# Two input blocks issued from ScalarE's queue, in a fused cross-attention kernel with remade orders

## The chip, the cores and the metric

The kernel runs on the 8 cores of one Trainium2 chip. Each core does the same program on its own share of the rows, with no exchange between cores. The time is the device time of the slowest core, in microseconds. The span of a core is the time from its first to its last instruction in the profile; it is a little shorter than the time.

## The reference

Two attention layers follow each other. All values are float32; `ctx` has 154 rows, `x` has 1024 rows per batch entry (4 entries), and the width is 256.

```python
# layer 0: one head of width 256, residual
q, k, v = x @ Wq, ctx @ Wk, ctx @ Wv
x = softmax(q @ k.T / 16) @ v + x
# layer 1: 16 heads of width 64, causal mask, residual, layer norm
Qh, Kh, Vh = heads(x @ W_Q), heads(ctx @ W_K), heads(ctx @ W_V)
c = softmax(Qh @ Kh.T / 8 + mask) @ Vh
x = layernorm(x + c @ W_O) * gamma + beta
```

## The kernel before

Each core takes one batch entry and every second row of it: 512 rows of x, in four tiles of 128 rows. The 154 context rows are cut into a main part of 128 and a tail of 26.

**Layer 0.** `keys0` multiplies ctx with Wk, `mix` multiplies the result with Wq, and `scores0 t` multiplies row tile t of x with that. So `keys0` needs the block `head` (Wk and ctx), `mix` needs `wq0_s`, tiles 0 and 1 need the first half of `x_halves`, and tiles 2 and 3 its second half. Softmax goes over `max0`, `exp0`, `inverse0` and `norm0`; `turn0` transposes, `y` multiplies with the values, `y_add` adds x, and `y_hi` and `y_lo` split the sum into two parts whose product is more exact. Every other large matrix is split so too: `_hi` is a rounded copy, `_lo` what is left over, and a product is made of three matmuls.

**Layer 1.** `keys g`, `queries p`, `values h` and `values_tail` are the projections; there are 16 steps s (4 head groups by 4 row tiles), each with two halves of `scores`, then `max`, `exp`, `inverse`, `norm`, and `turn`. `attend p` multiplies with the values and `project p t` adds head pair p into the output sum of row tile t. `keep` adds the residual. At the end, `moments`, `deviation`, `rstd`, `centre` and `result` make the layer norm for tiles 0 and 1 together, then for tile 2, then for tile 3.

**What sets the order.** The dictionary `ORDERS` holds one list of steps for each of TensorE, ScalarE, VectorE and GpSimd; each engine runs its list from front to back and waits on semaphores where a step needs another engine's result. `PLACES` says which of the eight PSUM banks a step of TensorE writes to; `free_bank` makes the step wait until the bank's user before it has been read. Some hi and lo copies can stand in the list of any of ScalarE, VectorE and GpSimd. The `norm` of step s may write only into a ring of three buffers, and `exp` of step s waits for `norm` of step s - 3.

**The loads.** All inputs but one lie in one packed array in DRAM. SyncE issues one DMA for each block, in a fixed order without waits: head, wq0, x0, x1, wv0, wk0, wq0_cols, wk1, wv0_cols, wv1_cols, wq1_cols, mask, wo0, wo1, and then the layer norm's factors. Until `head` is there, TensorE repeats a matmul on zeros (`warm`, line 989).

In the profile's names, PE is TensorE's matmul and PEld its weight load, DVE is VectorE, ACT ScalarE, POOL GpSimd, SP SyncE. Buffers that share memory show up under one name: the blocks wk0, wk1, wv0_cols and wv1_cols as `pt_main`, the split copies of W_V as `cT_hi` and `cT_lo`. Buffer numbers are left out, so `wq0_s` is `wq_s` and `wv0_s` is `wv_s`.

Of the kernel before, what the change touches and what calls it, by code (L numbers as in the profile page):

```python
# [10 lines left out]
P = 128  # L11
# [49 lines left out]
    ("scores", 2, 1): "job0", ("scores", 3, 0): "scores0", ("scores", 3, 1): "acc0",
    ("scores", 4, 0): "turned_tail", ("scores", 4, 1): "turned_main", ("scores", 5, 0): "scores1",
    ("scores", 5, 1): "job1", ("scores", 6, 0): "turned_main", ("scores", 6, 1): "acc1",
    ("scores", 7, 0): "turned_tail", ("scores", 7, 1): "job0", ("scores", 8, 0): "turned_main",
    ("scores", 8, 1): "scores0", ("scores", 9, 0): "turned_tail", ("scores", 9, 1): "scores1",
    ("scores0", 0): "scores0", ("scores0", 1): "job1", ("scores0", 2): "job0", ("scores0", 3): "acc1",
    ("tail", 0): "job0", ("tail", 1): "acc1", ("tail", 2): "turned_tail", ("tail", 3): "job1",
    ("tail_last",): "job1", ("turn", 0): "scores0", ("turn", 1): "turned_tail", ("turn", 10): "scores0",
    ("turn", 11): "scores1", ("turn", 12): "turned_main", ("turn", 13): "scores0", ("turn", 14): "job0",
    ("turn", 15): "scores1", ("turn", 2): "scores0", ("turn", 3): "acc1", ("turn", 4): "turned_tail",  # L70
    ("turn", 5): "acc0", ("turn", 6): "scores0", ("turn", 7): "turned_main", ("turn", 8): "job1",
    ("turn", 9): "scores0", ("turn0_main",): "scores1", ("turn0_tail",): "job1", ("values", 0): "turned_main",
    ("values", 1): "turned_tail", ("values0_main",): "turned_tail", ("values0_tail",): "acc0",
    ("values_tail",): "acc1", ("y", 0): "job1", ("y", 1): "scores1",
# [19 lines left out]
        attend_half 6 0, attend_half 7 0, turn 14, project 0 2, project 4 2, turn 15, project 6 1,
        project 3 2, project 7 1, project 6 0, attend_half_tail 6 1, project 7 0, attend_half_tail 7 1,
        attend_half 6 1, attend_half 7 1, keep 3, project 2 3, project 1 3, project 6 2, project 0 3,
        project 7 2, project 6 3, project 5 3, project 3 3, project 4 3, project 7 3""",
    "scalar": """
        keys0_out, mix_out, exp0 0, exp0 1, exp0 2, exp0 3, ctx_hi, values0_hi, turn0_hi, keys_hi 0,
        keys_hi 1, y_hi 0, y_hi 1, keys_hi 2, queries_hi 0, queries_hi 1, keys_twice 1, wv_hi 2,  # L100
        queries_hi 2, exp 0 0, exp 0 1, exp 1 0, exp 1 1, keys_hi 3, exp 2 0, queries_hi 3, exp 2 1,
        exp 3 0, exp 3 1, values_out 0, values_tail_hi, exp 4 0, turned_out 0, exp 4 1, queries_hi 4,
        turned_out 1, exp 5 0, tail_hi 0, values_tail_twice, values_out 1, exp 5 1, exp 6 0, queries_hi 5,
        exp 6 1, exp 7 0, exp 7 1, attend_hi 0, attend_hi 1, turned_out 4, exp 8 0, exp 8 1, turned_out 5,
        queries_hi 6, turned_out 6, exp 9 0, tail_hi 1, keys_twice 3, exp 9 1, queries_hi 7, exp 10 0,
# [1216 lines left out]
```

## Time and profile before

| | us |
|---|---|
| median of 2 runs | 87.42 (87.33 to 87.52) |
| the profiled execution | 87.35 |
| its longest span (core 7) | 85.6 |
| spans of the other cores | 84.4 to 85.5 |
| PE busy on core 7 | 79.5 |
| ACT, DVE, POOL busy on core 7 | 62.7, 65.2, 56.5 |

The profiled execution lies 0.07 under the median, and 1.8 of it lie outside the span. Busy times are sums over the whole span; in the middle of the span ACT, DVE and POOL are nearly as full as PE, and at both ends they are not.

### The profile page before, as it was taken

The page shows a single profiled execution, that of the slowest core. Times are in us where ns is not written, and L with a number is a line of the kernel's source. Part 1 is how long each engine was busy: PE and PEld are TensorE (multiplying, and loading weights), DVE is VectorE, ACT ScalarE, POOL GpSimd, SP SyncE. Part 2 cuts the span into 40 slices and gives each one's busy share as a digit, 9 for nine tenths or more (in the row PEclk, how much of TensorE's full clock was granted, in tenths as well). Part 3 has the DMA queues.
Part 4 walks back from the last instruction along what each step waited for, and adds up shares of the span by engine and source line. Part 5 has one row for each costly group of instructions (what it writes and reads, how often), then busy time and mean ns, then how long its engine had stood idle before and what let it go on. Part 6 is the DMA issues. An engine that isn't in the chain of part 4 may idle for free.

```text
span 85.6 us, 1727 instructions; the slowest of 8 cores (84.4 to 85.6 us)
## 1 busy us (share of the span) xinstructions
PE 79.5 (93%) x548; PEld 66.6 (78%) x548; DVE 65.2 (76%) x157; ACT 62.7 (73%) x212; POOL 56.5 (66%) x78
## 2 busy tenths in 40 slices
PE   5999799799999999999999999999999999999910
PEld 5999559585899788898729998749995696997900
DVE  1012749979899999999999998899995593369990
ACT  6011548936699999999999999998795987944110
POOL 4999001989993999999969899688468339400000
PEclk9999999999999999999999999999999999999995
DMA  1968999999300000000000000000000000000311
GB/s 26 303 157 257 337 306 295 304 359 349 124 0 8 0 0 0 0 8 0 0 4 0 0 8 0 0 0 0 4 0 0 0 8 0 0 0 0 118 66 61
DMA packets 2744, 6.63 MB, mean 78 GB/s; under 512 B 304, under 2 KB 944, under 8 KB 2736
## 3 DMA queue, kind: packets, MB, share of 16 engines
q1 hardware_dynamic: 2736, 6.54, 23.9%
q8 instruction: 4, 0.07, 0.3%
q14 instruction: 4, 0.03, 0.1%
HBM read 6.01 MB, written 0.52 MB: 76 GB/s over the span
## 4 chain that ended last, share of the span: by engine, by line
PE 78%; DMA 8%; DVE 8%; issue 2%; SPq 1%
PE acc L952 10%; DMA x_halves<-packed_dram 8%; PE job L964 5%; PE scores L1150 4%; PE scores L964 4%; PE job L1185 3%; PE turned_tail L976 2%; PE job L969 2%; PE turned_main L952 2%; PE scores L969 2%; PE scores L1185 2%; DVE x_halves L867 2%; PE turned_tail L952 2%; DVE yT L882 2%; DVE stats L856 2%
## 5 line engine op out<-in xcount | busy, mean ns | idle before, releaser
L407 POOL TENSOR_TENSOR probs<-exps,inv_sums 128x512 f32<-128x512 f32 (+1 forms) x32 | 21.6, 698 | 7.4 <-DVE inv_sums L813 7.4
L413 POOL TENSOR_TENSOR wq_lo<-wq_raw,wq_hi 128x512 fp32r<-128x512 f32 x4 | 5.1, 1286 | 6.2 <-DVE wq_hi L751 6.2
L590 ACT ACTIVATE exps<-scores,neg_max 128x154 f32<-128x154 f32 x20 | 7.8, 409 | 0.9 <-DVE neg_max L807 0.8
L952 PE MATMUL acc<-wo_hi,cT_hi 128*128 128x256 f32 x24 | 7.6, 315 | 0.0
L952 PE MATMUL acc<-wo_hi,cT_lo 128*128 128x256 f32 x24 | 6.7, 281 | 0.0
L952 PE MATMUL acc<-wo_lo,cT_hi 128*128 128x256 f32 x24 | 6.7, 279 | 0.0
L413 POOL TENSOR_TENSOR wo_lo<-wo_raw,wo_hi 128x512 fp32r<-128x512 f32 x4 | 5.1, 1282 | 1.1 <-DVE wo_hi L756 1.1
L413 POOL TENSOR_TENSOR cT_lo<-pt_main,cT_hi 128x512 fp32r<-128x512 f32 x4 | 5.6, 1394 | 0.1
L952 PEld LDWEIGHTS acc<-wo_hi,cT_hi 128*128 128x128 f32 x24 | 4.5, 189 | 0.8 <-issue 0.8
L1150 PE MATMUL scores<-ident,probs 128*128 128x128 f32 x32 | 4.9, 275 | 0.0
L989 PE MATMUL scores<-yT 128*128 128x128 f32 x16 | 3.8, 431 | 1.1 <-DVE yT L885 1.1
L807 DVE TENSOR_REDUCE neg_max<-scores 128x2 f32<-128x308 f32 x10 | 4.6, 471 | 0.2
L590 ACT ACTIVATE exps<-turned_main,neg_max 128x154 f32<-128x154 f32 x12 | 4.7, 418 | 0.0
L590 ACT ACTIVATE exps<-job,neg_max 128x154 f32<-128x154 f32 x12 | 4.6, 395 | 0.1
L952 PEld LDWEIGHTS acc<-wo_lo,cT_hi 128*128 128x128 f32 x24 | 4.6, 190 | 0.0
L952 PEld LDWEIGHTS acc<-wo_hi,cT_lo 128*128 128x128 f32 x24 | 4.5, 188 | 0.0
L590 ACT ACTIVATION_READ_ACCUMULATOR exps<-scores,neg_max 128x1 f32 x20 | 4.5, 225 | 0.0
L989 PEld LDWEIGHTS scores<-yT 128*128 128x128 f32 x16 | 3.5, 331 | 1.1 <-DVE yT L885 1.1
L700 DVE TENSOR_SCALAR keys<-turned_main 128x154 f32<-128x154 f32 x1 | 0.3, 319 | 5.0 <-PE turned_main L976 5.0
L696 DVE TENSOR_TENSOR pt_tail<-job,pt_tail 64x256 fp32r<-64x256 f32 (+2 forms) x7 | 3.7, 535 | 0.2
L590 ACT ACTIVATE exps<-turned_tail,neg_max 128x154 f32<-128x154 f32 x10 | 3.9, 402 | 0.1
L590 ACT ACTIVATE exps<-acc,neg_max 128x154 f32<-128x154 f32 x10 | 3.9, 409 | 0.0
(315 smaller groups left out, 297.8 us busy)
## 6 DMA issues: line engine op xcount, KB each, us to landing
pt_main<-packed_dram SPq DMA_DIRECT2D x4, 512.0 KB, 11.0
wq_raw<-packed_dram SPq DMA_DIRECT2D x2, 512.0 KB, 11.1
wo_raw<-packed_dram SPq DMA_DIRECT2D x2, 512.0 KB, 13.9
x_halves<-packed_dram SPq DMA_DIRECT2D x2, 256.0 KB, 6.3
out_dram<-yT SPq DMA_DIRECT2D x4, 128.0 KB, 1.7
head<-packed_dram SPq DMA_DIRECT2D x1, 416.0 KB, 3.4
wq_s<-packed_dram SPq DMA_DIRECT2D x1, 256.0 KB, 4.1
wv_s<-packed_dram SPq DMA_DIRECT2D x1, 256.0 KB, 7.4
```

Of the source, the lines that this page charges most:

```text
L407: last = pool.tensor_tensor(dst, exps[:, s % RING, :, first:first + width], inv_sums[:, t, :].unsqueeze(2).broadcast_to([P, HG, width]), A ...
L413: return pool.tensor_tensor(dst, whole, hi.bitcast(F32), ALU.subtract)
L590: last = act.activation(exps[:, s % RING, h, :], bank_of("scores", s, pair)[:, a * J:(a + 1) * J], ACT.Exp, bias=neg_max[:, t, h:h + 1], a ...
L696: return dve.tensor_tensor(dst, whole, hi.bitcast(F32), ALU.subtract)
L807: dve.tensor_reduce(neg_max[:, t, 2 * pair:2 * pair + 2], two, AX.X, ALU.max, negate=True)\
L856: dve.bn_stats(stats[:, t, :], sums_of(t)).then_inc(stats_ready, 1)
L952: last = pe.matmul(dst, a, b, start=start and k == 0 and m == 0, stop=stop and k == n - 1 and m == 2, skip_group_check=not (start and stop))
L964: pe.matmul(dst, left[k][m], right[k][0], start=k == 0 and m == 0, stop=False, skip_group_check=not stop)
L969: last = pe.matmul(dst, left[k][0], right[k][1], start=False, stop=stop and k == n - 1, skip_group_check=not stop)
L989: pe.matmul(bank_of("warm")[:, 0:P], zeros, zeros, start=True, stop=True)
L1150: last = pe.transpose(bank_of("turn", s)[:, h * P:(h + 1) * P], probs[:, s % RING, h * JM:(h + 1) * JM], ident[:, :])
L1185: last = pe.matmul(rows[a * DK:(a + 1) * DK, :], v_main[:, (HG * g + h) * DK:(HG * g + h + 1) * DK], pt_main[:, g % 2, h, :], start=False, ...
```

## The change

The DMAs of `wq0` and of the second half of x move from SyncE's queue to ScalarE's: they are now ScalarE's first two instructions. SyncE issues the other blocks in the same order as before. `ORDERS` and `PLACES` have been made anew throughout; the steps, their arithmetic and their buffers are the same. Some copies change engine: `wq_hi 1` (the second quarter of W_Q) goes from VectorE to ScalarE, `wq_hi 3` from GpSimd to ScalarE, and a few others trade places.

```diff
+            act.dma_start(flat(wq0_s[:, :, :]), rows_of("wq0")).then_inc(wq0_in, 16)
+            act.dma_start(flat(x_halves[:, 1, :, :]), rows_of("x1")).then_inc(xT_in[1], 16)
             act.wait_ge(zeroed, 3)
...
             block_in(head[:, :], "head", head_in)
-            block_in(flat(wq0_s[:, :, :]), "wq0", wq0_in)
-            for half in range(2):
-                block_in(flat(x_halves[:, half, :, :]), f"x{half}", xT_in[half])
+            block_in(flat(x_halves[:, 0, :, :]), "x0", xT_in[0])
             block_in(flat(wv0_s[:, :, :]), "wv0", wv0_in)
...
-    ("values_tail",): "acc1", ("y", 0): "job1", ("y", 1): "scores1",
+    ("values_tail",): "turned_main", ("y", 0): "scores0", ("y", 1): "acc0",
...
-        turn0 1, turn0 2, turn0 3, keys 0, keys 1, y 0, y 1, keys 2, queries 0, queries 1, scores 0 0,
+        turn0 1, turn0 2, turn0 3, keys 0, y 0, y 1, keys 1, keys 2, queries 0, queries 1, scores 0 0,
```

**The first instructions of SP and ACT.** SP before (head, wq0 under the name wq_s, both halves of x, wv0 under wv_s, wk0 under pt_main):

```order
L357 DMA head<-packed_dram 128x832
L357 DMA wq_s<-packed_dram 128x512
L357 DMA x_halves<-packed_dram 128x512 x2
L357 DMA wv_s<-packed_dram 128x512
L357 DMA pt_main<-packed_dram 128x1024
```

ACT now:

```order
L640 DMA wq0_s<-packed_dram 128x512
L641 DMA x_halves<-packed_dram 128x512
L643 ACT_TABLE_LOAD
L643 ACTIVATE sums0<-eps 128x1 [waits zeroed]
L483 ACTIVATE keys0<-job0 128x154 [waits keys0_ready]
```

Two DMAs that stood second and fourth on SP now stand ahead of ACT's table load.

**VectorE from the last step of layer 0's softmax to the second layer's first keys.** Before (L718 is `norm0`, v0_main_lo and v0_tail are `values0_lo`, q_last0 and pt0_tail `turn0_lo`, L740 `y_add`, yT_lo `y_lo`, L763 `keys_lo`):

```order
L718 TENSOR_SCALAR probs0<-probs0,inv_sums0 128x154
L696 TENSOR_TENSOR v0_main_lo<-turned_tail,v0_main_hi 128x256
L696 TENSOR_TENSOR v0_tail<-acc0,v0_tail 32x256
L751 CAST wq_hi<-wq_raw0 128x2x256 x2
L696 TENSOR_TENSOR q_last0<-scores1,q_last0 128x512
L696 TENSOR_TENSOR pt0_tail<-job1,pt0_tail 32x512
L763 SCALAR_TENSOR_TENSOR keys_lo<-job0,keys_hi 64x2x154 x2
L740 TENSOR_TENSOR yT<-job1,x_halves 128x512
L740 TENSOR_TENSOR yT<-scores1,x_halves 128x512
L696 TENSOR_TENSOR yT_lo<-yT,yT_hi 128x512 x2
L763 SCALAR_TENSOR_TENSOR keys_lo<-scores0,keys_hi 64x2x154 x2
```

Now:

```order
L719 TENSOR_SCALAR probs0<-probs0,inv_sums0 128x154 x2
L752 CAST wq_hi<-wq_raw0 128x2x256
L697 TENSOR_TENSOR v0_main_lo<-job1,v0_main_hi 128x256
L697 TENSOR_TENSOR v0_tail<-job0,v0_tail 32x256
L697 TENSOR_TENSOR q_last0<-acc0,q_last0 128x512
L697 TENSOR_TENSOR pt0_tail<-scores1,pt0_tail 32x512
L741 TENSOR_TENSOR yT<-scores0,x_halves 128x512
L741 TENSOR_TENSOR yT<-acc0,x_halves 128x512
L697 TENSOR_TENSOR yT_lo<-yT,yT_hi 128x512 x2
L764 SCALAR_TENSOR_TENSOR keys_lo<-job0,keys_hi 64x2x154 x2
L764 SCALAR_TENSOR_TENSOR keys_lo<-turned_main,keys_hi 64x2x154 x2
```

One of two wq_hi copies left VectorE and the other moved ahead of `values0_lo`; the first `keys_lo` moved behind the whole of y. `values0_lo`'s second half now reads bank job0, which `keys 0` writes next.

**GpSimd between the first wq_lo and the first norm.** Before (wv_hi and wv_lo lie in cT_hi and cT_lo, beside pt_main; the last two rows are `norm 0`):

```order
L413 TENSOR_TENSOR wq_lo<-wq_raw0,wq_hi 128x2x256 x2
L432 CAST cT_hi<-pt_main 128x2x256
L413 TENSOR_TENSOR ctx_lo<-head,ctx_hi 128x256
L432 CAST cT_hi<-pt_main 128x2x256
L418 CAST wq_hi<-wq_raw1 128x2x256
L413 TENSOR_TENSOR cT_lo<-pt_main,cT_hi 128x2x256
L413 TENSOR_TENSOR wq_lo<-wq_raw1,wq_hi 128x2x256
L413 TENSOR_TENSOR cT_lo<-pt_main,cT_hi 128x2x256
L432 CAST cT_hi<-pt_main 128x2x256
L413 TENSOR_TENSOR cT_lo<-pt_main,cT_hi 128x2x256
L407 TENSOR_TENSOR probs<-exps,inv_sums 128x512
L407 TENSOR_TENSOR probs<-exps,inv_sums 128x4x26
```

Now:

```order
L412 TENSOR_TENSOR ctx_lo<-head,ctx_hi 128x256
L431 CAST cT_hi<-pt_main 128x2x256
L412 TENSOR_TENSOR cT_lo<-pt_main,cT_hi 128x2x256
L431 CAST cT_hi<-pt_main 128x2x256
L417 CAST wq_hi<-wq_raw1 128x2x256
L431 CAST cT_hi<-pt_main 128x2x256
L422 CAST wo_hi<-wo_raw 128x512
L412 TENSOR_TENSOR cT_lo<-pt_main,cT_hi 128x2x256
L456 CAST cT_hi<-qT_hi 128x512
L456 CAST cT_hi<-qT_hi 64x512
L412 TENSOR_TENSOR wq_lo<-wq_raw1,wq_hi 128x2x256
L412 TENSOR_TENSOR cT_lo<-pt_main,cT_hi 128x2x256
```

`ctx_lo` is now the first step behind the two wq_lo, and `wo_hi 0` and `queries_twice 2` (the two L456 rows) stand ahead of `norm 0`, which comes next. On ScalarE, `ctx_hi`, which `ctx_lo` waits for, moved from behind the last `exp0` to behind both `y_hi`.

## Rows read from the trace of the kernel before

**Rows 1.** Spans of two cores, with their mean granted TensorE clock.

```profile
core 5: 85.5 us, clock 1.000
core 7: 85.6 us, clock 0.989
```

**Rows 2.** The page, busy us of each engine, share of the span, instructions.

```profile
PE 79.5 (93%) x548; PEld 66.6 (78%) x548; DVE 65.2 (76%) x157; ACT 62.7 (73%) x212; POOL 56.5 (66%) x78
```

**Rows 3.** DMA issues: size of one, median us from issue to landing.

```profile
head<-packed_dram SPq DMA_DIRECT2D x1, 416.0 KB, 3.4
wq_s<-packed_dram SPq DMA_DIRECT2D x1, 256.0 KB, 4.1
```

**Rows 4.** Timeline of core 7 from 0 to 10 us: start, us, what, [idle before].

```profile
0.74 0.38 SPq L357 DMA_DIRECT2D head<-packed_dram  x1
1.17 0.42 SPq L357 DMA_DIRECT2D wq_s<-packed_dram  x1
...
4.42 0.91 PEld L976 LDWEIGHTS job<-head 128*128 128x128 f32 x4
...
7.56 0.76 PE L1035 MATMUL scores<-mix,x_halves 128*128 128x154 f32 x4
...
9.31 0.79 PE L1035 MATMUL job<-mix,x_halves 128*128 128x154 f32 x4 [0.47 <-DMA x_halves<-packed_dram]
```

**Rows 5.** The same stretch of core 5, the second to fourth score tiles.

```profile
8.99 1.21 PE L1035 MATMUL job<-mix,x_halves 128*128 128x154 f32 x8
```

**Rows 6.** Windows of core 7: busy us by engine, PEclk, DMA share, GB/s.

```profile
2.00:3.00 1.00, 1.00 (x7) 1.00 (x6) 0.00 (x0) 0.22 (x2) 1.00 (x3) 1.00 0.88 336
...
5.00:6.00 1.00, 1.00 (x8) 0.85 (x6) 0.00 (x0) 0.30 (x1) 1.00 (x3) 1.00 0.42 115
```

**Rows 7.** Timeline of core 7, from keys 0 to the first maximum of layer 1.

```profile
13.40 1.09 PEld L976 LDWEIGHTS job<-head,pt_main 128*128 128x128 f32 x8
...
14.05 0.76 DVE L751 CAST wq_hi<-wq_raw 128x512 fp32r<-128x512 f32 x2
...
16.35 0.47 PE L964 MATMUL job<-q_last,v_main_hi 128*128 128x512 f32 x1 [0.58 <-issue]
16.35 0.96 DVE L763 SCALAR_TENSOR_TENSOR keys_lo<-job,keys_hi 64x308 fp32r<-64x308 f32 x2
...
19.08 1.70 DVE L696 TENSOR_TENSOR yT_lo<-yT,yT_hi 128x512 fp32r<-128x512 f32 x2
19.19 0.63 ACT L484 ACTIVATE yT_hi<-yT 128x512 fp32r<-128x512 f32 x1 [0.29 <-DVE yT L740]
...
22.00 0.69 DVE L696 TENSOR_TENSOR qT_lo<-scores,qT_hi 128x512 fp32r<-128x512 f32 x1 [0.34 <-ACT qT_hi L484]
...
24.20 0.48 DVE L804 TENSOR_TENSOR turned_main<-turned_main,mask 128x308 f32<-128x308 f32 x1
```

**Rows 8.** Timeline of POOL on core 7, from ctx_lo to the first norm.

```profile
17.70 0.73 POOL L413 TENSOR_TENSOR ctx_lo<-head,ctx_hi 128x256 fp32r<-128x256 f32 x1
...
20.20 1.72 POOL L413 TENSOR_TENSOR cT_lo<-pt_main,cT_hi 128x512 fp32r<-128x512 f32 x1
...
23.14 1.29 POOL L413 TENSOR_TENSOR cT_lo<-pt_main,cT_hi 128x512 fp32r<-128x512 f32 x1
...
27.85 1.36 POOL L407 TENSOR_TENSOR probs<-exps,inv_sums 128x512 f32<-128x512 f32 x2 [1.50 <-DVE inv_sums L813]
29.16 1.16 POOL L457 CAST cT_hi<-qT_hi 128x512 fp32r<-128x512 f32 x2
```

**Rows 9.** Timeline of ACT on core 7, the first exp of step 4.

```profile
34.66 0.39 ACT L590 ACTIVATE exps<-turned_tail,neg_max 128x154 f32<-128x154 f32 x1
```

**Rows 10.** Timeline of core 7, tile 2's norm.

```profile
80.61 0.29 ACT L638 ACTIVATE deviation<-mean_var,eps 128x1 f32<-128x1 f32 x1 [2.25 <-DVE mean_var L859]
...
81.01 0.15 DVE L874 RECIPROCAL rstd<-deviation 128x1 f32<-128x1 f32 x1
```

**Rows 11.** The chain of core 7: the last product for tiles 0 and 1.

```profile
76.14 0.36 PE acc L952 x3
```

More of the change, by code:

```diff
@@ new lines @@
+        project 7 2, project 1 3, project 6 3, project 2 3, project 3 3, project 7 3""",
+    "scalar": """
+        keys0_out, mix_out, exp0 0, exp0 1, exp0 2, exp0 3, values0_hi, turn0_hi, wq_hi 1, keys_hi 0,
+        y_hi 0, y_hi 1, ctx_hi, keys_hi 1, keys_hi 2, queries_hi 0, wv_hi 3, queries_hi 1, wq_hi 3,
+        keys_twice 1, queries_hi 2, exp 0 0, keys_hi 3, exp 0 1, exp 1 0, exp 1 1, exp 2 0, queries_hi 3,
+        exp 2 1, exp 3 0, exp 3 1, values_out 0, values_tail_hi, exp 4 0, queries_hi 4, turned_out 0,
+        exp 4 1, turned_out 1, values_tail_twice, tail_hi 0, exp 5 0, values_out 1, turned_out 3,
+        queries_hi 5, exp 5 1, exp 6 0, exp 6 1, attend_hi 0, attend_hi 1, exp 7 0, exp 7 1, turned_out 4,
+        exp 8 0, exp 8 1, exp 9 0, queries_hi 6, exp 9 1, keys_twice 3, tail_hi 1, turned_out 7, exp 10 0,
+        queries_hi 7, exp 10 1, exp 11 0, attend_hi 2, exp 11 1, attend_hi 3, turned_out 8, turned_out 9,
+        exp 12 0, exp 12 1, exp 13 0, exp 13 1, tail_hi 2, exp 14 0, exp 14 1, attend_hi 4, attend_hi 5,
+        turned_out 12, exp 15 0, exp 15 1, tail_half_hi 0, turned_out 13, root_table, attend_half_hi 6 0,
+        attend_half_hi 7 0, tail_half_hi 1, turned_out 15, deviation 0, attend_half_hi 6 1,
+        attend_half_hi 7 1, deviation 1, deviation 2""",
@@ new lines @@
+    "vector": """
+        keys0_out, mix_out, max0 0, inverse0 0, max0 1, norm0 0, max0 2, max0 3, inverse0 1, norm0 1,
+        inverse0 2, inverse0 3, norm0 2, norm0 3, wq_hi 0, values0_lo, turn0_lo, y_add 0, y_add 1, y_lo 0,
+        y_lo 1, keys_lo 0, keys_lo 1, queries_lo 0, keys_lo 2, queries_lo 1, max 0 0, max 0 1, max 1 0,
+        max 1 1, max 2 0, queries_lo 2, inverse 0, max 2 1, max 3 0, inverse 1, max 3 1, keys_lo 3,
+        queries_lo 3, max 4 0, inverse 2, inverse 3, max 4 1, values_tail_lo, turned_out 2, max 5 0,
+        queries_lo 4, tail_lo 0, max 5 1, keys_twice 2, inverse 4, max 6 0, max 6 1, queries_lo 5,
+        inverse 5, max 7 0, attend_lo 0, max 7 1, inverse 6, max 8 0, max 8 1, inverse 7, attend_lo 1,
+        max 9 0, turned_out 5, max 9 1, turned_out 6, inverse 8, max 10 0, inverse 9, queries_lo 6,
+        tail_lo 1, max 10 1, max 11 0, max 11 1, queries_lo 7, inverse 10, attend_lo 2, max 12 0,
+        attend_lo 3, inverse 11, max 12 1, max 13 0, turned_out 10, max 13 1, max 14 0, max 14 1,
+        turned_out 11, inverse 12, tail_lo 2, inverse 13, wo_hi 3, max 15 0, inverse 14, attend_lo 4,
+        attend_lo 5, max 15 1, tail_half_lo 0, inverse 15, turned_out 14, attend_half_lo 6 0,
+        attend_half_lo 7 0, tail_half_lo 1, moments 0, rstd 0, centre 0, attend_half_lo 6 1,
@@ L127 @@
     "gpsimd": """
[L128 to L132 removed]
+        wq_lo 0, wq_lo 1, ctx_lo, wv_hi 0, wv_lo 0, wv_hi 1, wq_hi 2, wv_hi 2, wo_hi 0, wv_lo 1,
+        queries_twice 2, wq_lo 2, wv_lo 2, norm 0, queries_twice 3, wv_lo 3, norm 1, norm 2, norm 3,
+        queries_twice 4, wo_lo 0, queries_twice 5, norm 4, wq_lo 3, norm 5, norm 6, norm 7, wo_hi 1,
+        queries_twice 6, norm 8, norm 9, queries_twice 7, wo_lo 1, norm 10, norm 11, wo_hi 2, wo_lo 2,
+        norm 12, norm 13, norm 14, wo_lo 3, norm 15""",
 }
@@ L350, in cross_attention, with rows_of, flat @@
         block = es.enter_context(nc.Block())
+        def rows_of(name):
+            w = WIDTH[name]
+            return packed[P * FIRST_COL[name]:P * (FIRST_COL[name] + w)].rearrange("(p w) -> p w", w=w)
+        def flat(tile):
+            return tile.rearrange("p a b -> p (a b)")
         @block.sync
```

112 lines of the change are left out of this document (37 added, 75 removed), and 2 rows, old and new, of the table PLACES.

## The prediction

> **What bounds the kernel now.** I read the spans of the cores first, then the busy times, the timeline of core 7 from the start, the waits and the chain, and last the first steps of layer 1 on VectorE and GpSimd, where the new orders differ most.
>
> Core 7 sets the time with 85.6 us, but core 5 needs 85.5 [rows 1]: a gain on one core alone is worth 0.1. PE is busy for 79.5 of core 7's 85.6 us [rows 2]. The 6.1 that are left are mostly the first microsecond and the end, where the layer norm runs after the last products; in between PE stands still for 0.47 at 9.31, where the second half of x is not there yet [rows 4], and for 0.58 ahead of y at 16.35 [rows 7]. So the kernel is bound by PE from the moment that `head` is there, with two short gaps. A change of the loads can move the start of that work, and new orders can close gaps or open others; neither makes PE's work less.
>
> At the start, `head` is issued at 0.74 and lands 3.4 later, at 4.1; wq0 is issued at 1.17 and lands at 5.3 [rows 3, 4]. PE loads the first weights of `keys0` at 4.42 [rows 4]. Core 5 has no wait at its score tiles: tiles 1 to 3 run in one piece at 8.99 [rows 5]. So the late half of x costs core 7 its 0.47 and costs core 5 nothing.
>
> **Part A, the loads.** The two issues cost ACT about 0.85 (two of 0.42, as the one of wq0 on SP [rows 4]), and nothing waits for that: ACT's first work is on the result of `keys0`, and that needs the weights of 4.42. SP has its later issues 0.85 sooner, and that is worth little where the data move no faster. What matters is how `head` and wq0 share the DMA engines now that they start together. No row of before shows two queues at work, so I bound it. If the engines serve `head` first, it lands at 4.1 as now, and PE loses nothing. If they serve both alike, `head` lands with wq0, at 5.3 at the latest, and PE starts 5.3 - 4.42 = 0.9 later. The window from 2 to 3 has a DMA share of 0.88 and 336 GB/s [rows 6], so there is hardly room to carry both at full speed; I take the middle, 4.7, which is 0.3 behind 4.42. Against that stands the wait of 0.47 on core 7, worth 0.1 because core 5 is next. A = +0.3 - 0.1 = **+0.2**, between -0.1 and +0.8.
>
> The Trainium skill, page "DMA: Bandwidth & Descriptors", section "Issuing engines are not separate DMA queues", says that issuing from several engines only saves the time of issuing. The window of 336 GB/s agrees with it, the one of 115 does not obviously [rows 6]. By that rule alone A would be about 0 and the sum 87.45.
>
> **Part B, from layer 0's softmax to the first maximum of layer 1.** Three things move. First, VectorE does one wq_hi copy instead of two (the pair took 0.76, so 0.38 goes [rows 7]), but that one now stands ahead of `values0_lo`, and `keys 0` writes to the bank that `values0_lo` reads. `values0_lo` ended where the wq_hi pair begins, at 14.05; with 0.38 ahead of it, and up to 0.3 because two `norm0` now stand behind the last reciprocal, it ends at about 14.7. So `keys 0`, which began at 13.40, waits until 14.7. Second, `keys 1` stood between `keys 0` and y and stands behind y now, and y's bank no longer waits for `turn0_lo`. With 1.09 for `keys 0` [rows 7], y can start at 15.8 instead of 16.35: the gap of 0.58 is traded for one of 1.3 at `keys 0`, and y comes 0.55 sooner because `keys 1` is out of its way. Third, the first `keys_lo`, 0.96 that ran ahead of y's addition, now stands behind `y_lo`. `y_lo` ended at 19.08 + 1.70 = 20.78; it would end at 20.2; then come 0.96 for `keys_lo` and the 3.4 that lay between 20.78 and the first maximum at 24.20, less the idle 0.34 in them: 20.2 + 0.96 + 3.4 - 0.34 = 24.2 [rows 7]. The first maximum is where it was. PE itself is a few tenths ahead there, which it can use only if ACT's exp, which wait for the maxima, don't hold the banks. B = **-0.1**, between -0.55 (all of y's gain is kept) and +0.3 (the two `norm0` cost what I allowed).
>
> **Part C, GpSimd ahead of the first norm.** GpSimd's third step, `ctx_lo`, waits for `ctx_hi`, which ACT now makes behind the second `y_hi`. That ended at 19.19 + 0.63 = 19.8, so with B's 0.55 at 19.3, and `ctx_hi`, half as wide as `y_hi`, ends by 19.9 at the latest [rows 7]. GpSimd had done `ctx_lo` at 17.70 [rows 8]. From 19.9 the new order has `ctx_lo` 0.73, five copies of about 0.58 (half of 1.16 for two [rows 8]), four subtractions of 1.29, the two copies of `queries_twice` 1.16, and `norm 0` 1.36: 0.73 + 2.9 + 5.16 + 1.16 + 1.36 = 11.3, so `norm 0` ends at 31.2. It ended at 29.2 before, after an idle 1.50 [rows 8], which is the cover that is used up. `norm 1` follows after 1.16 + 1.29 + 1.36 = 3.8, at 35.0. The ring of three makes `exp 4` wait for `norm 1`; it began at 34.66 [rows 9]. That would be 0.35 late, and ACT has no idle time there to take it up; PE's `turn 1`, next in line, waits for the same `norm 1`. Instructions start a little before the one ahead has ended (the 0.73 of `ctx_lo` began at 17.70, and so on), some 0.05 each for fourteen of them, which would take the 0.35 away; the subtraction at 20.20 took 1.72 instead of 1.29 [rows 8], and if two are like that `norm 1` is late by 1.2. C = **+0.2**, between 0 and +1.2.
>
> **Part D, the end.** VectorE's `rstd 0` now stands ahead of `centre 0`. For tile 2, `deviation` starts on ACT at 80.61 and `rstd` at 81.01 [rows 10]; before, `centre` filled these 0.4, and for tiles 0 and 1 VectorE would now stand still for them. On the other side, PE's order leaves one product more (0.36 [rows 11]) behind the last one for tiles 0 and 1, so the layer norm of these can begin 0.36 sooner. D = **0**, between -0.36 and +0.4.
>
> The middle, from step 5 to the last, has the same steps on PE and ACT's load there differs by one copy only; I have nothing from the rows for either sign and set it to 0.
>
> **Sum.** 87.35 (the profiled execution, 0.07 under the median) + 0.2 - 0.1 + 0.2 + 0 = **87.65**.
>
> **The rivals.** *Head is starved* (slower). If the two queues take turns fully, `head` lands with wq0: PE starts 0.9 later on every core, and the first half of x lands with the second, at 9.31, where the score tiles of 7.56 then begin; the pair takes 0.79, so core 7 is late by 0.8 too [rows 4]. 87.35 + 0.9 - 0.1 - 0.1 + 0.2 = 88.3, and with C at its end 89.3. It decides from the point where `head` lands after 4.7; beyond 2% (89.1) it also needs `norm 1` late by about 1. For it: the 0.88 share. Against it: `head` gets its packets in first if ACT's issue comes second. The Trainium skill, same page, section "Queues, rings and completion order", says that each DMA engine takes packets from its queues in turn; no run here has shown that yet.
>
> *The gap in the load is filled* (faster). From 5 to 6 the DMA share is 0.42 at 115 GB/s [rows 6]. If a second queue keeps the engines at the 336 of the window before, 220 KB more are moved there, 0.65 us of loading; then `head` is no later and x is early. A = -0.1, B keeps its -0.55 because VectorE's inputs all come sooner, C = 0, D = -0.3: 86.4. To be faster by 2%, 1.75 would have to go; PE's two gaps add up to 1.05 [rows 4, 7], so that needs much of the end as well.
>
> *The queue makes no difference*: ACT's blocks come after `head` and land as before. A = 0, 87.35 + 0 - 0.1 + 0.2 = 87.45.
>
> **How the numbers follow.** Forecast (`head` somewhat late, the orders even out): 0.48. Head is starved: 0.20, of which half has C at its end, past 2%. Gap filled: 0.22, of which a quarter goes past 2% with an order that closes more gaps than I found. No difference: 0.10. A difference under 2% (1.75 us) is about what this kernel's measurement can tell from no change. Faster by over 2%: 0.06; slower: 0.11 (0.10 and 0.01 of the rest); within: 0.83. The range goes from the gap filled, 86.4, a little below it, to between the two prices of the starved head: 86.3 to 89.0. About 0.08 is left out on each side.
>
> **What would show it.** A: in the new profile, the time of PE's first `keys0` weights against 4.42, the landing of `head` against 3.4 after its issue, and no wait for x on core 7. If `head` lands by 4.2 with wq0 beside it, A was wrong. B: PE idle ahead of `keys 0`, released by VectorE; y at about 15.8 plus what A shifts; the first maximum no earlier than y's shift explains. C: GpSimd idle until `ctx_hi`, no idle ahead of `norm 0`, and ACT's `exp 4` released by GpSimd. D: VectorE idle for 0.4 ahead of `rstd 0`. The whole would be wrong if a wait opens in the middle, where I set 0: a stall of PE of over 1 us between 40 and 76 would be my miss.

## The result, and the profile after

The change made the kernel slower: 91.13 us (90.03 to 91.69, 11 runs) against 87.81 (87.28 to 96.04, 10 runs) for the kernel before beside it, a ratio of 1.0339, interval 1.0278 to 1.0401. Two of the experiments below have too few undisturbed runs for a ratio, and the ratios of e5, e6, e7, e10 and e11 rest on so few that they count as unclear, so all of these are read from their traces first. The profiled execution took 91.35.

The spans of all cores come first. Before, they lay between 84.4 and 85.6.

```profile
core 0: 88.3 us, clock 1.000
core 1: 85.5 us, clock 0.996
core 2: 85.3 us, clock 0.995
core 3: 88.3 us, clock 0.972
core 4: 84.8 us, clock 0.987
core 5: 88.1 us, clock 1.000
core 6: 89.5 us, clock 0.992
core 7: 85.0 us, clock 0.993
```

The eight cores fall into two groups: 1, 2, 4 and 7 are within 0.6 of where they were, 0, 3, 5 and 6 are later by 2.6 to 5.1. In each of the pairs 0 and 1, 2 and 3, 4 and 5, 6 and 7 one core is early and one late. Which of the two it is changes: in another execution of the same kernel core 4 has 88.4 and core 5 has 85.5. So the question is what differs between core 4 and core 6. The DMA issues on the page of core 6 (size, us from issue to landing):

```profile
head<-packed_dram SPq DMA_DIRECT2D x1, 416.0 KB, 6.5
wq_s<-packed_dram ACTq DMA_DIRECT2D x1, 256.0 KB, 6.7
```

`head` took 6.5 instead of 3.4, and came 0.2 ahead of wq0; on core 7 before it came 1.1 ahead, being issued 0.43 earlier [rows 3, 4]. On core 4 it took 4.1, with wq0 at 4.3. Over the eight cores `head` took 4.1 to 4.6 on the early ones and 6.2 to 6.5 on the late ones, always 0.2 ahead of wq0; before, 3.0 to 4.0 on all. TensorE's timeline of core 4 (`keys0` is L977, the first score tile L1036):

```profile
4.87 0.79 PE L977 MATMUL job<-head 128*128 128x154 f32 x4 [0.30 <-DMA head<-packed_dram]
5.49 0.69 PE L977 MATMUL turned_main<-head 128*128 128x154 f32 x4
6.14 0.50 PE L1009 MATMUL job<-keys,wq_s 128*128 128x154 f32 x2
...
7.65 0.76 PE L1036 MATMUL turned_main<-mix,x_halves 128*128 128x154 f32 x4
```

And of core 6:

```profile
7.30 1.39 PE L977 MATMUL job<-head 128*128 128x154 f32 x4 [2.46 <-DMA head<-packed_dram]
8.49 1.23 PE L977 MATMUL turned_main<-head 128*128 128x154 f32 x4
9.51 0.72 PE L1009 MATMUL job<-keys,wq_s 128*128 128x154 f32 x2
...
12.31 1.10 PE L1036 MATMUL turned_main<-mix,x_halves 128*128 128x154 f32 x4
```

Two losses are seen here. TensorE begins `keys0` 2.4 later than on core 4 (7.30 - 4.87). Then the same matmuls take 1.39 and 1.23 instead of 0.79 and 0.69, and from `keys0` to the first score tile it takes 5.0 instead of 2.8: another 2.2. Together 4.7, the difference of the two spans (89.5 - 84.8). From the first score tile on nothing is lost: core 6 needs 77.2 to the end, core 4 77.2, and core 0 of the kernel before needed 77.1 from its own first tile at 8.32.

Core 4 is a favourable measure for the second loss. In the kernel before, core 7 and then core 0 began like this:

```profile
4.63 0.94 PE L976 MATMUL job<-head 128*128 128x154 f32 x4
```

```profile
4.63 1.23 PE L976 MATMUL job<-head 128*128 128x154 f32 x4
5.65 1.23 PE L976 MATMUL turned_main<-head 128*128 128x154 f32 x4
...
8.32 0.76 PE L1035 MATMUL scores<-mix,x_halves 128*128 128x154 f32 x4
```

Core 0's `keys0` was slow there too, with no idle time ahead of it, and from `keys0` to the first score tile the eight cores of before took 2.8 to 3.8. Against core 0 of before, core 6 reaches that tile 12.31 - 8.32 = 4.0 later: 2.7 by its start and 1.3 by the slower matmuls. The start at 4.63, the same on five cores of before, is where the `warm` matmuls end, which run up to it without a gap; on core 7 `head` had then been there since 4.2.

Windows show how the data came. Core 7, early, has more than core 6 in each of the three (columns as in [rows 6]):

```profile
2.00:3.00 1.00, 1.00 (x7) 1.00 (x6) 0.00 (x0) 0.99 (x2) 1.00 (x3) 1.00 0.86 249
3.00:4.00 1.00, 1.00 (x7) 1.00 (x7) 0.00 (x0) 0.15 (x1) 1.00 (x1) 1.00 1.03 323
4.00:5.00 1.00, 0.84 (x4) 0.54 (x3) 0.00 (x0) 0.00 (x0) 1.00 (x2) 1.00 0.91 319
```

Core 6, to the landing of `head`:

```profile
2.00:3.00 1.00, 1.00 (x7) 1.00 (x6) 0.00 (x0) 0.99 (x2) 1.00 (x3) 1.00 0.57 98
3.00:4.00 1.00, 1.00 (x7) 1.00 (x7) 0.00 (x0) 0.15 (x1) 1.00 (x1) 1.00 0.95 281
4.00:5.00 1.00, 0.84 (x4) 0.54 (x3) 0.00 (x0) 0.00 (x0) 1.00 (x2) 1.00 1.00 266
5.00:6.00 1.00, 0.00 (x0) 0.00 (x0) 0.00 (x0) 0.00 (x0) 1.00 (x3) 1.00 0.94 169
6.00:7.00 1.00, 0.00 (x0) 0.00 (x0) 0.00 (x0) 0.00 (x0) 1.00 (x3) 1.00 0.87 249
```

By 7.0 core 6 had moved 98 + 281 + 266 + 169 + 249 = 1063 KB, and `head`, 416 KB, was not complete. `head` and wq0 are 672 KB: so much of x0 and of the second half of x went ahead of the last parts of `head`. Two things add up here. From its first data to the landing of `head` core 6 moved 223 GB/s (from 2.17 to 7.25) and core 7 289 (1.74 to 5.32); before, core 7 moved 278 (1.72 to 4.18). So both cores moved more ahead of the end of `head` than before, about 1.13 and 1.03 MB instead of 0.68, and the late one was slower besides. Why it is slower no run here shows.

The PEclk column (third from the right) is 1.00 where core 6's `keys0` is slow, but the trace has no record of core 6's clock ahead of 13.0, so that is no reading. Core 3, another late core, has records. It began `keys0` at 7.06, after 2.23 of idle time, at the fast rate (0.79), and turned slow 1.1 later:

```profile
8.00:9.00 1.00, 1.00 (x6) 0.84 (x6) 0.32 (x1) 0.19 (x1) 0.39 (x1) 0.60 1.00 301
9.00:10.00 1.00, 1.00 (x5) 1.00 (x5) 0.00 (x0) 0.00 (x0) 0.00 (x0) 0.50 1.01 381
```

Its clock was at 0.50 from 9 to 11, the lower of the two levels (1.2 instead of 2.4 GHz), and its matmuls had the slow rate until 11.6. On core 6 the ratio of 1.8 fits the same two levels.

Each of the 16 DMA engines reports its own part of `head`. These landings, us from the start of the span, are listed from the traces, first core 0 before, then core 6 after:

```
before 0: 3.76 3.77 3.78 3.81 3.85 3.88 3.90 3.91 3.94 4.00 4.01 4.02 4.13 4.14 4.29 4.41
after 6:  4.93 5.00 5.06 5.10 5.17 5.30 5.33 5.43 5.51 5.96 6.42 6.48 6.74 6.75 6.99 7.25
```

Before, the 16 parts lie within 0.65; after, within 2.3 (on the early core 4, within 0.7). `head` is there when the last of them is.

### The profile page after: what moved, and what is told of

It is laid out like the page before. It is cut to its first block, busy times and chain, and to the rows that moved or that the text cites. A ratio compares the mean times of both kernels' runs of the same rounds, so it can differ in the third digit from the quotient of the medians.

```text
span 89.5 us, 1729 instructions; the slowest of 8 cores (84.8 to 89.5 us)
## 1 busy us (share of the span) xinstructions
PE 81.4 (91%) x548; PEld 68.8 (77%) x548; DVE 64.1 (72%) x156; ACT 63.8 (71%) x214; POOL 55.3 (62%) x77
## 4 chain that ended last, share of the span: by engine, by line
PE 78%; DVE 10%; DMA 7%; ACT 1%; issue 1%
PE acc L953 9%; DMA head<-packed_dram 7%; PE acc L965 6%; PE job L977 4%; PE job L953 3%; PE scores L1151 3%; PE scores L1186 3%; PE acc L970 3%; PE turned_main L977 2%; PE job L1151 2%; PE job L1186 2%; PE turned_main L1151 2%; PE job L1136 2%; PE turned_main L953 2%; DVE x_halves L868 2%; DVE yT L883 2%
## 5 line engine op out<-in xcount | busy, mean ns | idle before, releaser
L589 ACT ACTIVATE exps<-job,neg_max 128x154 f32<-128x154 f32 x22 | 8.5, 403 | 0.2
L589 ACT ACTIVATE exps<-scores,neg_max 128x154 f32<-128x154 f32 x14 | 5.4, 409 | 0.1
L589 ACT ACTIVATE exps<-turned_tail,neg_max 128x154 f32<-128x154 f32 x14 | 5.4, 397 | 0.1
L808 DVE TENSOR_REDUCE neg_max<-job 128x2 f32<-128x308 f32 x11 | 5.1, 470 | 0.5 <-PE job L953 0.4
L412 POOL TENSOR_TENSOR cT_lo<-pt_main,cT_hi 128x512 fp32r<-128x512 f32 x4 | 5.1, 1280 | 0.1
L589 ACT ACTIVATION_READ_ACCUMULATOR exps<-job,neg_max 128x1 f32 x22 | 4.8, 219 | 0.0
L637 ACT ACTIVATE deviation<-mean_var,eps 128x1 f32<-128x1 f32 (+1 forms) x3 | 0.9, 294 | 5.0 <-DVE mean_var L860 5.0
L456 POOL CAST cT_lo<-qT_hi 128x512 fp32r<-128x512 f32 (+1 forms) x4 | 2.3, 608 | 2.9 <-ACT qT_hi L483 2.9
```

The source lines that it names most:

```text
L412: return pool.tensor_tensor(dst, whole, hi.bitcast(F32), ALU.subtract)
L456: pool.tensor_copy(stack(p)[rows, a, :], qT[0][rows, p % 4, :].bitcast(F32)).then_inc(q_twice, 1)
L589: last = act.activation(exps[:, s % RING, h, :], bank_of("scores", s, pair)[:, a * J:(a + 1) * J], ACT.Exp, bias=neg_max[:, t, h:h + 1], a ...
L808: dve.tensor_reduce(neg_max[:, t, 2 * pair:2 * pair + 2], two, AX.X, ALU.max, negate=True)\
```

## The experiments

Theory 1 puts the loss on the second queue: `head` shares the engines with it, and TensorE starts late. Theory 2 puts it on the new orders. The runs e1 to e4 were made on one chip, e5 to e11 on a second, e12 to e14 on a third, each beside the kernel before.

**e1, the new orders alone.**

```diff
-            act.dma_start(flat(wq0_s[:, :, :]), rows_of("wq0")).then_inc(wq0_in, 16)
-            act.dma_start(flat(x_halves[:, 1, :, :]), rows_of("x1")).then_inc(xT_in[1], 16)
...
             block_in(head[:, :], "head", head_in)
+            block_in(flat(wq0_s[:, :, :]), "wq0", wq0_in)
             block_in(flat(x_halves[:, 0, :, :]), "x0", xT_in[0])
+            block_in(flat(x_halves[:, 1, :, :]), "x1", xT_in[1])
```

> The new orders and banks, with all blocks on SyncE's queue in the order of before. Theory 1 (the second queue takes turns with head, so head lands late and TensorE starts late): head lands 3.0 to 4.0 after its issue as before, TensorE starts on keys0 at 4.4 to 4.6, and since the four early cores of the changed kernel spanned 84.8 to 85.5 with a start 0.3 to 0.8 late, the time is 86.0 to 87.2, ratio 0.985 to 0.997. Theory 2 (the new orders cost it, by keys 0's wait of 0.73 and by ctx_lo late): 89.5 to 91, ratio 1.025 to 1.04.

Measured: ratio 1.0026 (0.9979 to 1.0074). `head` took 3.1 to 4.1. The loss is gone, and theory 2 falls; but the orders gain nothing either: the ratio is 0.6% above theory 1's upper end.

**e2, the queue alone.** The loads of the changed kernel under `ORDERS` and `PLACES` of before.

> The orders and banks of before, with wq0 and the second half of x on ScalarE's queue. Theory 1: head lands 4.1 to 6.5 after its issue, on one core of each pair about 2 later than on its neighbour, and the time is 90 to 91.5, ratio 1.03 to 1.045. Theory 2: head's lateness is made up later, 87 to 88, ratio 0.995 to 1.005.

Measured: 1.0481 (1.0363 to 1.0600). The DMA issues of core 7 and of its neighbour, core 6:

```profile
head<-packed_dram SPq DMA_DIRECT2D x1, 416.0 KB, 6.8
wq_s<-packed_dram ACTq DMA_DIRECT2D x1, 256.0 KB, 6.9
```

```profile
head<-packed_dram SPq DMA_DIRECT2D x1, 416.0 KB, 4.2
wq_s<-packed_dram ACTq DMA_DIRECT2D x1, 256.0 KB, 4.3
```

So the queue alone brings all of the loss, with the same two groups.

**e3 and e4, one of the two blocks on ScalarE's queue.** e3 leaves wq0 there and moves the second half of x back behind x0; e4 leaves the second half of x there and moves wq0 back behind `head`.

> The changed kernel with only wq0 on ScalarE's queue; the second half of x is SyncE's third block. Theory 1, taking turns: head meets the same 256 KB of wq0 from the start, so head lands with wq0 as in the changed kernel, 4.1 to 6.5 after its issue, and the time is 89.5 to 91. If it is instead the amount on the second queue (wq0 and half of x, 512 KB) that holds head back, head lands about 1 earlier on the late cores and the time is 88 to 89.5. Theory 2: as the changed kernel, 90 to 91.5, with head landing 3.0 to 4.0 after its issue on most cores.

> The changed kernel with only the second half of x on ScalarE's queue; wq0 is SyncE's second block again. Theory 1: it is then half of x that takes turns with head, and the same number of packets, so head lands 4.1 to 6.5 after its issue, wq0 lands some 0.7 behind it instead of 0.2, and the time is 90 to 91.5. If being second on ScalarE's queue had made x harmless, what matters is which block is beside head, and the answer is still the same size; a time under 88 would speak against taking turns. Theory 2: 90 to 91.5 with head at 3.0 to 4.0.

Measured: e3 1.0299 (1.0217 to 1.0380), `head` at 4.2 to 5.2 on one core of each pair and 6.1 to 6.7 on the other; e4 1.0334 (1.0243 to 1.0426), 4.1 to 4.5 and 6.0 to 7.1. Half of the data on the second queue costs as much as all of it, whichever block it is.

**e5, the second queue started late.**

```diff
             act.activation(sums0[:, 0:1], eps[:, :], ACT.Exp)
+            act.dma_start(flat(wq0_s[:, :, :]), rows_of("wq0")).then_inc(wq0_in, 16)
+            act.dma_start(flat(x_halves[:, 1, :, :]), rows_of("x1")).then_inc(xT_in[1], 16)
```

with the two lines taken out at ScalarE's start.

> The changed kernel with ScalarE's two DMAs behind its table load and first activation, so issued at about 3.0 instead of 0.73. Theory 1 (head shares the engines with what is issued beside it): head's data have nearly all moved when the second queue has work, so head lands 3.0 to 4.1 after its issue and TensorE starts at 4.5 to 4.9; wq0 then has to land by about 6 so as not to stop mix, and shares with x0 and wv0: 87 to 88.5, ratio 1.0 to 1.01. If a second queue costs by being there at all, whenever it starts, head is still late on four cores and it stays at 90 to 91.5.

Measured: 1.0156 (1.0065 to 1.0248). `head` took 3.2 to 3.8 on all cores and TensorE began `keys0` at 4.28 to 4.63, so what is issued later does not hold `head` back. But now wq0 is late, landing 5.5 to 6.7 after its issue, and the first score tile starts at 8.3 to 9.5. The loss has moved to the next block. The ratio lies above the expected upper end of 1.01, but its interval reaches below it.

**e6, `head` cut over both queues.** Rows 0 to 63 on SyncE's queue, 64 to 127 on ScalarE's, all else on SyncE's.

> The new orders, all blocks on SyncE's queue but for the rows 64 to 127 of head, which go from ScalarE's queue; wq0 follows on SyncE's. Theory 1: now what runs beside the first half of head is the second half, so head lands with little else ahead of it, 3.0 to 4.3 after its issue, and the time is 86.5 to 88, ratio 0.99 to 1.005. If the mere use of two queues at the start is the cost, head lands 4.1 to 6.5 as in the changed kernel and it is 90 to 91.5.

Measured: 1.0275 (1.0194 to 1.0356); `keys0` starts at 4.95 to 5.88. The half on ScalarE's queue was complete first (3.2 after its issue on core 4), the half on SyncE's last (4.3). The expectation of theory 1 failed: even the two halves of the one wanted block are later together than the whole in one queue.

**e7, only the mask on ScalarE's queue.**

```diff
+            act.dma_start(mask[:, :], rows_of("mask")).then_inc(mask_in, 16)
             act.wait_ge(zeroed, 3)
...
-            block_in(mask[:, :], "mask", mask_in)
```

on top of e1.

> The new orders with wq0 and both halves of x on SyncE's queue, and on ScalarE's, at its start, only the mask: 77 KB in as many packets as wq0 has (128), of 616 bytes instead of 2048. Theory 1 by bytes: head is later by what 77 KB take, about 0.25, and a bit more on the late cores: 87.5 to 88.7, ratio 1.0 to 1.01. By packets or by the mere second queue: as late as with wq0 there, 90 to 91.5.

Measured: 1.0256 (1.0156 to 1.0356). Core 0, then its neighbour, core 1:

```profile
head<-packed_dram SPq DMA_DIRECT2D x1, 416.0 KB, 6.3
wq_s<-packed_dram SPq DMA_DIRECT2D x1, 256.0 KB, 6.5
mask<-packed_dram ACTq DMA_DIRECT2D x1, 77.0 KB, 6.4
```

```profile
head<-packed_dram SPq DMA_DIRECT2D x1, 416.0 KB, 4.1
wq_s<-packed_dram SPq DMA_DIRECT2D x1, 256.0 KB, 4.3
mask<-packed_dram ACTq DMA_DIRECT2D x1, 77.0 KB, 4.3
```

This was the surprise: 77 KB, which take 0.23 at the 336 GB/s of [rows 6], put `head` at 4.9 to 6.4 after its issue on cores 0, 2, 4 and 6, 0.8 to 2.3 more than the latest of e1, and at 3.5 to 4.1 on the others. Bytes do not set the late core's delay. On core 0, 15 of the 16 parts of `head` were there by 5.38 and the last came at 7.00.

**e9, ten KB.** The first 16 rows of the mask on ScalarE's queue, the other 112 in their old place.

> The new orders, with only the first 16 rows of the mask (10 KB) on ScalarE's queue at its start and all else on SyncE's. If the late core's delay goes by the second queue's packets (128 for wq0 and for the mask alike), 16 of them delay head by an eighth of about 2, so 0.3 at most: 87.3 to 88.5, ratio 0.995 to 1.01. If it goes by there being a second queue at all, head lands 4.9 to 6.5 after its issue on one core of each pair again: 89.5 to 91, ratio 1.02 to 1.035. By bytes alone it is as with the new orders alone, ratio 1.0026.

Measured: 89.26 (89.23 to 90.05) beside 87.40; no ratio. `head` took 3.2 to 3.8 on five cores and 4.5 or 4.6 on three, where `keys0` starts at 5.31 to 5.35. That is between the two answers: `head` on the three is 0.4 to 0.5 behind the latest of e1. One core of e10 took 4.5 with a single queue, so this is at the edge of what a single queue shows. Together with e3 and e7 (as many packets, a third of the bytes, nearly the same delay) the number of packets fits better than the bytes; that the delay grows with it is not shown.

**e11, nothing behind `head` and wq0.**

```diff
             block_in(head[:, :], "head", head_in)
+            sp.wait_ge(head_in, 16)
...
+            act.wait_ge(head_in, 16)
             act.dma_start(flat(x_halves[:, 1, :, :]), rows_of("x1")).then_inc(xT_in[1], 16)
```

> The changed kernel in which SyncE holds x0 and all that follows, and ScalarE the second half of x, until head has landed: head shares the engines with wq0 alone. If what holds head back on the late cores is the blocks behind it, which engines that are done with head and wq0 go on to, head lands 4.1 to 5.0 after its issue on all cores; x then comes late (issued near 5.5, landing near 8.5), so the time says little: 89 to 91. If the late core's delay is in the second queue by itself, head still lands at 6 to 6.5 on four cores, and the time is 92 or more.

Measured: 1.0506 (1.0431 to 1.0582), x being late. `head` took 3.8 to 4.5 on six cores and 5.2 or 5.3 on two, instead of 6.2 to 6.5 on four. Core 5, 6.3 in the changed kernel:

```profile
head<-packed_dram SPq DMA_DIRECT2D x1, 416.0 KB, 4.5
wq_s<-packed_dram ACTq DMA_DIRECT2D x1, 256.0 KB, 4.7
```

So the blocks behind `head`, not wq0 alone, make more than half of the late cores' delay. The core of each pair whose data begin later had `head` after 3.8 on average before, 6.3 in the changed kernel and 4.9 here; wq0 still lands 0.2 behind `head` on all eight. This fits engines that, done with their own parts, go on to x0 while another still has `head` to do.

**e8, TensorE kept busy.** `WARM = 16` instead of 8 in the changed kernel.

> The changed kernel with 16 instead of 8 warming matmuls, so that TensorE is busy until about 7.1 on every core. If the idle 2.2 to 2.5 ahead of keys0 also costs by the slow matmuls that follow it (keys0 1.40 and 1.23 instead of 0.79 and 0.69), keys0 and mix run at the fast rate on the late cores, their first score tile is at about 10.1 instead of 11.2 to 12.3, and the time is 88.8 to 90, ratio 1.01 to 1.025, although the early cores start 2 later. If the rate has nothing to do with the idle time, keys0 stays at 1.40 and 1.23, and it is 91 or more.

Measured: 90.36 (89.05 to 90.80); no ratio. Core 0, whose `head` took 6.4:

```profile
7.18 0.79 PE L977 MATMUL job<-head 128*128 128x154 f32 x4 [0.74 <-DMA head<-packed_dram]
7.81 0.69 PE L977 MATMUL turned_main<-head 128*128 128x154 f32 x4
9.97 0.76 PE L1036 MATMUL turned_main<-mix,x_halves 128*128 128x154 f32 x4
```

In the changed kernel core 0 began `keys0` at 7.03 and its first score tile at 11.35, after 4.3; here it takes 2.8. All eight cores of this run have `keys0` at the fast rate. So with TensorE kept at work up to about 7 the slow matmuls are gone, worth 1.5 on this core against the changed kernel. Idle time is not all of it: core 0 of the kernel before was slow without any, and core 1 of e2, which began `keys0` at 7.19 after 2.3 of idle time, was fast.

**e10 and e14, `values0_lo` ahead of `wq_hi 0`; e13, e1 again beside e14; e12, only the second half of x on ScalarE's queue, and late.** In e1 `keys 0` waited 0.72 to 1.58, because `wq_hi 0` stands ahead of `values0_lo` and on four cores waits for its block too. e10 and e14 are e1 with

```diff
-        inverse0 2, inverse0 3, norm0 2, norm0 3, wq_hi 0, values0_lo, turn0_lo, y_add 0, y_add 1, y_lo 0,
+        inverse0 2, inverse0 3, norm0 2, norm0 3, values0_lo, wq_hi 0, turn0_lo, y_add 0, y_add 1, y_lo 0,
```

> The new orders with all blocks on SyncE's queue and one step moved: on VectorE values0_lo stands ahead of wq_hi 0 again. In the new orders alone keys 0 waited 0.72 for values0_lo on four cores, 1.16 to 1.21 on three and 1.58 on the slowest, where wq_hi 0 waited for its block. If that wait is a real cost of part B, keys 0 waits 0.4 or less on every core, the slowest core gains about 1 and the time is 86.3 to 87.5, ratio 0.983 to 0.997. If the wait is covered later, by VectorE's maxima, the ratio stays at 1.0 to 1.005.

> The new orders on one queue once more, beside the next kernel on one chip. The first time it was 1.0026, on another chip than the kernel with values0_lo first (1.0124, where every core of one die had a mean granted clock of 0.956 to 0.967 against 0.988 to 1.0 in the kernel before). If that clock belongs to the chip and to the new orders' fuller TensorE, this kernel shows it too there, and a ratio of 1.005 to 1.015; if closing the wait ahead of keys 0 alone brought it, this kernel has 0.98 to 1.0 on all cores and a ratio near 1.0026.

> values0_lo ahead of wq_hi 0, on one queue, beside the kernel above. TensorE's wait ahead of keys 0 is 0.39 instead of 0.72 to 1.58, so at an equal clock it is 0.3 to 1.0 faster than the kernel above, a ratio lower by 0.003 to 0.01. If the granted clock falls on a die because TensorE now rests less, it is equal or slower, ratio 1.005 to 1.015, with the clock row below 1 between 20 and 40.

> The changed kernel with wq0 on SyncE's queue again, and only the second half of x on ScalarE's, issued behind its table load and first activation, at about 3.0. If head is held back by what runs beside it and behind it from the start, this second queue comes too late to do so: head lands 3.0 to 4.1 after its issue, wq0 as in the kernel before, x1 (first needed at about 9.2) in time, and the ratio is that of the new orders on one queue, to within 0.01. If a second queue costs whenever it is used, the ratio is 1.015 or more above it.

Measured: e10 1.0124 (1.0104 to 1.0145), e13 1.0013 (0.9963 to 1.0062), e14 0.9965 (0.9932 to 0.9997), e12 1.0074 (1.0036 to 1.0111). The wait at `keys 0` was 0.39 in e10 as meant, but its ratio is above both expected ranges. Windows of core 7 in e10, then in e14, the same program on another chip:

```profile
20.00:30.00 10.00, 10.00 (x53) 9.10 (x52) 8.60 (x18) 9.14 (x32) 9.17 (x12) 0.83 0.18 68
```

```profile
20.00:30.00 10.00, 10.00 (x59) 9.03 (x58) 9.21 (x21) 9.59 (x34) 9.92 (x13) 1.00 0.30 88
```

TensorE is busy for all ten us in both. In e10 the granted clock was 0.83 of full speed there, in e14 1.00. On e10's chip every core of one die had a mean of 0.956 to 0.967 in all five runs, the kernel before 0.987 or more on all cores. With the clock at 1.00, e14 is the fastest version of this study, by 0.35% against the kernel before, with an interval that only just leaves out no change, and by 0.5% against e13 beside it, as expected, though the two intervals overlap. The closed wait is not what lowered the clock: e8, with the changed kernel's orders and the wait, has 0.81 from 30 to 39 on core 7 of the same chip. All of e5 to e11, which have the new orders, show means of 0.955 to 0.968 there on some cores in some executions; the kernel before beside them has 0.987 or more. Why the new orders lose clock on this chip, and not on the others, stays open. As e5 to e11 ran on it, up to 1.6% of their ratios, the distance from e10 to e14, may be its clock; the landings are not touched by it.

In e12 `head` took 3.1 to 4.5 (in e13 3.3 to 4.0), but wq0 5.7 to 6.7 instead of 4.0 to 5.4 (core 5):

```profile
wq_s<-packed_dram SPq DMA_DIRECT2D x1, 256.0 KB, 6.4
```

and the first score tile starts at 8.5 to 9.5. The ratio is within the expected 0.01 of e13's, but a late second queue is not harmless as expected: here it held back wq0, which SyncE's queue had in work just then.

## Why the prediction was wrong, step by step

**What bounds the kernel** held in the main: TensorE from the start of `keys0`, and the slowest core sets the time. With a late core in each pair the time was a late core's. But on five cores of before that start was the end of the `warm` matmuls at 4.63, not the landing of `head`; the 4.42 of the sum is a weight load, so its middle, 4.7, was worth 0.1 rather than 0.3.

**Part A failed, in its bound.** The step "If they serve both alike, `head` lands with wq0, at 5.3 at the latest" is half right: `head` did land 0.2 ahead of wq0 on all eight cores, which fits queues that take turns, 128 packets of the one against 128 of the other. The Trainium skill, page "DMA: Bandwidth & Descriptors", section "Queues, rings and completion order", says so of the packets of each engine, and the 0.2 in the trace agrees. But 5.3 was the landing of wq0 in the old order, from one queue. TensorE began at 4.87 to 5.36 on the early cores, 0.2 to 0.7 behind 4.63 and so within the price that I had as upper end, and at 7.03 to 7.30 on the late ones, 2.4 to 2.7 behind. Three things were missing from the bound. Blocks behind `head` share too (e11). Of two neighbouring cores the one whose data begin to move later, and then move more slowly (223 against 289 GB/s), pays about 2 more; in the changed kernel, e2, e3, e4 and e7 that was one core of every pair, and its delay hardly depends on the bytes beside `head` (e7). And TensorE, idle for 2.2 to 2.5, has its slow stretch later and longer: the late cores take 4.1 to 5.0 from `keys0` to the first score tile, the cores of before 2.8 to 3.8, and with TensorE kept at work core 0 takes 2.8 (e8). The term that I set at +0.2, with 0.8 as upper end, came out at 2.7 us, by the ratio of the whole less that of e1, 3.1%.

The 0.47 that core 7 waited for x is gone, as forecast, and worth nothing, as other cores set the time.

The Trainium skill, page "DMA: Bandwidth & Descriptors", section "Issuing engines are not separate DMA queues", says that only issuing time is saved. By that rule A was near zero; e2, at 1.0481, shows that a second queue also changes the order in which blocks are complete.

**The rival "`head` is starved"** named the mechanism, full turns, with a chance of 0.20 and a time of 88.3, and needed part C to pass 2%. Its time was 2.8 short, for the same three reasons. **"The gap in the load is filled"** did not happen: on core 6 the window from 5 to 6 moved 169 against 115 before [rows 6], but what it moved was not what TensorE waited for.

**Part B** had its mechanism right and its sizes off. `keys 0` waits for VectorE, 0.72 on core 4 instead of 1.3. y came sooner than the forecast 0.55: counted from the first score tile, 14.61 - 7.65 = 7.0 on core 4, against 16.20 - 8.32 = 7.9 on core 0 before. The row at which layer 1's first maximum begins, 24.20 in [rows 7], is at 23.07 on core 4, 0.3 to 0.8 sooner by that count (against cores 0 and 7 before, core 7's 0.47 for x taken off); I had it unmoved.

**Part C missed its wait.** GpSimd is idle until `ctx_hi`, as said, but `exp 4` on core 4 starts right behind ScalarE's own copies, which end at 33.42:

```profile
31.89 1.53 ACT L483 ACTIVATE v_tail_hi<-turned_main 32x256 fp32r<-32x256 f32 x4
33.49 0.39 ACT L589 ACTIVATE exps<-turned_tail,neg_max 128x154 f32<-128x154 f32 x1
```

GpSimd on that core (`norm 0` is the row at 28.42, `norm 1` the first two of the six instructions at 32.10):

```profile
18.51 0.94 POOL L412 TENSOR_TENSOR ctx_lo<-head,ctx_hi 128x256 fp32r<-128x256 f32 x1 [1.86 <-ACT ctx_hi L483]
...
28.42 1.36 POOL L406 TENSOR_TENSOR probs<-exps,inv_sums 128x512 f32<-128x512 f32 x2
...
32.10 4.00 POOL L406 TENSOR_TENSOR probs<-exps,inv_sums 128x512 f32<-128x512 f32 x6
```

`ctx_lo` starts at 18.51, not 19.9, and `norm 0` ends at 29.8, 1.4 ahead of the 31.2 that I had. A third of the 4.00 puts the end of `norm 1` at 33.4, just when ScalarE is free: `exp 4` loses less than 0.1 to it by this estimate, and C is 0, the lower end.

**Part D** is as described: VectorE stands 0.36 ahead of `rstd 0` (core 6):

```profile
80.14 0.76 DVE L857 BATCH_NORM_STATS2 stats<-acc 128x6 f32<-128x256 f32 x2 [0.34 <-PE acc L953]
...
81.54 0.17 DVE L875 RECIPROCAL rstd<-deviation 128x2 f32<-128x2 f32 x1 [0.36 <-ACT deviation L637]
...
86.94 0.48 DVE L883 SCALAR_TENSOR_TENSOR yT<-x_halves,rstd,affine_b 128x256 f32<-128x256 f32 x1
```

From the first statistics to the last row's end it takes 7.28, before 6.90 on core 7. B's gain can pay for that, which no run shows by itself: B, C and D together, forecast at +0.1, came out at 0.0026 of 87.8, or 0.2 (-0.2 to 0.65), in e1 and 0.1 in e13. **The middle**, set to 0, shows no wait of TensorE above 1 us.

## What to carry to other kernels

A load that the first work waits for should be alone in front. Here a second queue beside it, even with 77 KB, delayed its last parts by 0.8 to 2.3 on one core of each pair, and the engine that started late also ran slowly for 3 to 6 us. When a bound is taken from "they share evenly", count all blocks that are queued on both sides, not the two at the front, and look at the slowest of all cores. What a reordering gains is best measured on one chip with the granted clock beside it.

## What the runs showed that was not expected

- With two queues at the start, one core of each neighbouring pair got `head` 4.1 to 5.3 after its issue and the other 6.0 to 7.4, in the five kernels with wq0 or x on the second queue from the start and nothing held back (the changed one, e2, e3, e4, e8); with one queue all cores had it by 4.1 in the kernel before, e1, e13 and e14. The early core is the one whose data begin to move first, in all 24 pairs of these kernels and e7, by 0.01 to 0.55. The cores of before start apart like that too, at 1.7 and 2.1, and there it moved the landing of `head` by at most 0.7. That the two cores share a path is a guess from this pattern; no run here took a neighbour away.
- 128 packets of 616 bytes on the second queue delayed the late cores' `head` by 0.8 to 2.3 (e7), and 16 of them perhaps delayed three cores' by 0.4 to 0.5 (e9). What a turn between queues costs by itself stays open.
- After 2.2 to 2.5 of idle time TensorE's first matmuls took 1.39 and 1.23 instead of 0.79 and 0.69 on three of four late cores. On the fourth they began fast, and its clock then fell to 0.50 from 8.2 to 11.6.
- One program had a granted clock of 0.83 between 20 and 30 on one chip and 1.00 on another, and was 1.2% slower there and 0.35% faster here than the kernel before (e10, e14).
